# Interleaving the next slice's normalization with the scan chunks in an RWKV and mixture-of-experts layer

## The edit

`prework` is cut into four parts: cast and square (`pre_cast`), moments (`pre_maux`), normalization and key mix (`pre_normk`), value mix (`pre_mixv`). Instead of standing together ahead of the four scan chunks of a slice, one part stands behind each chunk. On ScalarE the reciprocal deviation of the next slice (`emit_rstd`) moves from ahead of the first reciprocal of the denominator (`emit_rden`) to behind the second one. No instruction is added or removed.

```diff
--- before.py
+++ after.py
@@ -191,18 +191,22 @@
                 VS.do(lambda: v.memset(Q_ch[:, :, 0:1], 0.0))
                 VS.do(lambda: v.memset(ones_b[:], 1.0), "setup")
 
-                def prework(sp):
+                def pre_cast(sp):
                     ssl = slice(sp * SCW, (sp + 1) * SCW)
                     if sp >= 1:
                         v.wait_ge(s_pe, MS(f"t:SQ1_{sp - 1}"))
                     v.wait_ge(s_dx2[sp % 2], 16 * (sp // 2 + 1))
                     VS.do(lambda ssl=ssl: v.tensor_copy(xb[:], acc[:, :, ssl]), f"xb{sp}")
                     VS.do(lambda: v.tensor_tensor(xsq[:], xb[:], xb[:], OP.mult), f"xsq{sp}")
+
+                def pre_maux(sp):
                     v.wait_ge(s_pe, MS(f"t:SQ1_{sp}"))
                     VS.do(lambda: v.tensor_scalar_mul(m1_sb[:], pb[0][:], 1.0 / C))
                     VS.do(lambda: v.tensor_tensor(tA[:], m1_sb[:], m1_sb[:], OP.mult))
                     VS.do(lambda: v.scalar_tensor_tensor(pb[2][:], pb[1][:], 1.0 / C, tA[:], OP.mult, OP.subtract))
                     VS.do(lambda: v.tensor_scalar_add(pb[2][:], pb[2][:], EPS), f"var1_{sp}")
+
+                def pre_normk(sp):
                     v.wait_ge(s_sc, MS(f"s:rstd1_{sp}"))
                     if sp >= 1:
                         VS.do(lambda: v.tensor_copy(ln1x[:, :, 0:1], ln1x[:, :, SCW:SCW + 1]))
@@ -221,12 +225,17 @@
                         VS.do(lambda cc=cc: v.scalar_tensor_tensor(
                             mx[:, cc, :], xsq[:, cc, :], TMK(cc), ln1x[:, cc, 0:SCW], OP.mult, OP.add))
                     VS.ms[f"v:mixk{sp}"] = VS.v
+
+                def pre_mixv(sp):
                     for cc in range(CC):
                         VS.do(lambda cc=cc: v.scalar_tensor_tensor(
                             mxb[:, cc, :], xsq[:, cc, :], TMV(cc), ln1x[:, cc, 0:SCW], OP.mult, OP.add))
                     VS.ms[f"v:mixv{sp}"] = VS.v
 
-                prework(0)
+                pre_cast(0)
+                pre_maux(0)
+                pre_normk(0)
+                pre_mixv(0)
                 for s_ in range(NSC):
                     ssl = slice(s_ * SCW, (s_ + 1) * SCW)
                     v.wait_ge(s_pe, MS(f"t:MAT{4 * s_ + 0}"))
@@ -250,8 +259,6 @@
                     for od in range(CC):
                         VS.do(lambda od=od: v.tensor_copy(v_sb[:, od, :], pb[od][:]))
                     VS.ms[f"v:vevac{s_}"] = VS.v
-                    if s_ + 1 < NSC:
-                        prework(s_ + 1)
                     for l in range(4):
                         ksl = slice(l * L, (l + 1) * L)
                         v.wait_ge(s_sc, MS(f"s:ea{s_}_{l}"))
@@ -274,6 +281,15 @@
                         VS.do(lambda: v.tensor_tensor(w1[:], w1[:], e_t[:], OP.mult))
                         VS.do(lambda ksl=ksl: v.tensor_tensor(
                             sry[:, :, ksl], srl[:, :, ksl], w1[:], OP.mult), f"sry{s_}_{l}")
+                        if s_ + 1 < NSC:
+                            if l == 0:
+                                pre_cast(s_ + 1)
+                            elif l == 1:
+                                pre_maux(s_ + 1)
+                            elif l == 2:
+                                pre_normk(s_ + 1)
+                            else:
+                                pre_mixv(s_ + 1)
                 sN = NSC - 1
                 v.wait_ge(s_pe, MS(f"t:MAT{4 * sN + 3}"))
                 for od in range(CC):
@@ -322,10 +338,12 @@
                         SS.do(lambda od=od: s.activation(srl[:, od, :], pb[od][:], AF.Exp, scale=-1.0),
                               f"sigread_{s_}" if od == CC - 1 else None)
                     SS.ms[f"s:sig{s_}"] = SS.v
+                    emit_rden(s_, 0)
+                    emit_ea(s_, 1)
+                    emit_rden(s_, 1)
                     if s_ + 1 < NSC:
                         emit_rstd(s_ + 1)
-                    emit_rden(s_, 0)
-                    for l in range(1, 4):
+                    for l in range(2, 4):
                         emit_ea(s_, l)
                         emit_rden(s_, l)
```

## What the kernel has to compute

```python
xx = jnp.concatenate([jnp.zeros_like(x[:, :1]), x[:, :-1]], axis=1)      # x is layernorm(input)
xk = x * time_mix_k + xx * (1.0 - time_mix_k)                            # xv, xr alike
k = jnp.einsum('btc,dc->btd', xk, W_key)                                 # v, r alike
sr = jax.nn.sigmoid(r)
# per channel, a scan over time (log-space form of p <- e^w p + e^k v, q <- e^w q + e^k):
#   y = (p + e^(u+k) v) / (q + e^(u+k))
wkv = _wkv(-jnp.exp(time_decay), time_first, k, v)
x = x_in + jnp.einsum('btc,dc->btd', sr * wkv, W_output)
...
# then a second layernorm, 15 routed experts (top 2 of 16, the last is the identity)
# and a shared expert gated by a causal convolution of width 3:
for e in range(E - 1):
    y = jax.nn.silu(flat @ expert_gate_w[e]) * (flat @ expert_up_w[e]) @ expert_down_w[e]
    routed = routed + combine[:, e:e + 1] * y
```

## Baseline

| | us |
|---|---|
| median of two runs | 2979.24 (2967.53 to 2990.95) |
| the profiled execution's own time | 2962.51 |
| span of its slowest core (core 1) | 2960.8 |
| spans of the eight cores | 2951.5 to 2960.8 |
| TensorE matmul busy | 1869.4 (63%) |
| VectorE busy | 1278.8 (43%) |
| ScalarE busy | 326.9 (11%) |
| chain that ended last | TensorE 51%, VectorE 9% |

### Profiler output for the unedited kernel

The page is one execution under the profiler, slowest core; times in us unless marked ns, Lnnn a source line. Parts: engine busy times, 40 slices in busy tenths (PEclk is TensorE's granted clock), DMA queues, the critical chain, the costliest instruction groups (busy, mean ns, idle before and its releaser), DMA issues.

```text
span 2960.8 us, 21639 instructions; the slowest of 8 cores (2951.5 to 2960.8 us)
## 1 busy us (share of the span) xinstructions
PE 1869.4 (63%) x7648; PEld 783.3 (26%) x7648; DVE 1278.8 (43%) x1772; ACT 326.9 (11%) x551; POOL 67.9 (2%) x88
## 2 busy tenths in 40 slices
PE   3522522522403259878878878878888888888785
PEld 1200200200101033333333333333333333333332
DVE  5375176175365562234424424424424424434433
ACT  0211211112220000010010010010010010010000
POOL 0000000000001000000000000000000000000000
PEclk7765766765756679989989889889898889889887
DMA  7601600700506200021321311212212213213103
GB/s 149 108 0 17 97 0 8 106 0 0 85 0 90 38 17 8 1 36 15 50 30 20 46 24 31 37 29 35 36 25 39 36 16 49 36 15 50 29 1 114
DMA packets 69194, 112.77 MB, mean 38 GB/s; under 512 B 2480, under 2 KB 37312, under 8 KB 68048
## 3 DMA queue, kind: packets, MB, share of 16 engines
q0 software_dynamic: 63856, 94.50, 21.9%
q1 hardware_dynamic: 5232, 16.91, 1.8%
HBM read 197.28 MB, written 8.52 MB: 70 GB/s over the span
## 4 chain that ended last, share of the span: by engine, by line
PE 51%; DVE 9%; issue 2%; ACT 1%; DVEq 0%; DMA 0%; ACTq 0%; POOLq 0%
PE pc L682 18%; PE pc L708 15%; PE pc L696 14%; DVE h L751 4%; DVE sg L750 4%; PE pc L647 2%; PE pc L666 1%; ACT sg L780 1%; PE pc L655 1%; DVE acc L724 1%; DVE h L721 1%; DVE acc L759 0%; DVE h L733 0%; DVEq L36 0%; DMA cb<-comb_dram 0%
## 5 line engine op out<-in xcount | busy, mean ns | idle before, releaser
L682 PE MATMUL pc<-ln2x,wsl 128*128 128x512 bf16 x1920 | 519.4, 437 | 190.9 <-ACT sg L780 189.9
L708 PE MATMUL pc<-h,wsl 128*128 128x512 bf16 x1920 | 461.4, 404 | 100.6 <-DVE h L751 99.9
L750 DVE TENSOR_TENSOR sg<-sg,pc 128x512 f32<-128x512 f32 x240 | 165.0, 687 | 822.0 <-PE pc L696 803.0
L696 PE MATMUL pc<-ln2x,wsl 128*128 128x512 bf16 x1920 | 427.6, 379 | 0.0
L759 DVE TENSOR_TENSOR acc<-acc,pc 128x512 f32<-128x512 f32 x480 | 330.2, 688 | 182.7 <-PE pc L708 144.2
L682 PEld LDWEIGHTS pc<-ln2x,wsl 128*128 128x128 bf16 x1920 | 206.1, 109 | 503.1 <-issue 341.3
L780 ACT ACTIVATE sg<-pc 128x512 f32<-128x512 f32 x240 | 143.3, 597 | 1522.0 <-PE pc L682 1015.8
L351 PE MATMUL pb<-sry,wsla 128*128 128x512 bf16 x256 | 64.3, 418 | 362.4 <-DVE k_sb L236 267.5
L708 PEld LDWEIGHTS pc<-h,wsl 128*128 128x128 bf16 x1920 | 190.3, 103 | 371.7 <-issue 191.7
L696 PEld LDWEIGHTS pc<-ln2x,wsl 128*128 128x128 bf16 x1920 | 187.6, 98 | 230.2
L351 PE MATMUL pb<-mx,wsla 128*128 128x512 bf16 x512 | 128.1, 417 | 127.0 <-DVE mx L221 100.7
(11 more groups left out here) (119 smaller groups left out, 918.1 us busy)
## 6 DMA issues: line engine op xcount, KB each, us to landing
wsl<-gw POOLq DMA_DIRECT2D x15, 1024.0 KB, 10.3
wsl<-uw POOLq DMA_DIRECT2D x15, 1024.0 KB, 10.8
wsl<-dw POOLq DMA_DIRECT2D x15, 1024.0 KB, 10.9
acc<-x SPq DMA_DIRECT2D x4, 2048.0 KB, 25.0
wsla<-wk POOLq DMA_DIRECT2D x4, 2048.0 KB, 18.6
wsla<-wv POOLq DMA_DIRECT2D x4, 2048.0 KB, 18.7
wsla<-wr POOLq DMA_DIRECT2D x4, 2048.0 KB, 29.2
wsla<-wo POOLq DMA_DIRECT2D x4, 2048.0 KB, 17.8
```

The costliest lines, as they stand in the source:

```text
L682: inst = t.matmul(pc4[tc][:], slot_ap(3 * e)[:, kc, ocI * 128:(ocI + 1) * 128], ln2x[:, kc, 2 + tc * 512: 2 + (tc + 1) * 512], start=(kc = ...
L696: inst = t.matmul(pc4[4 + tc][:], slot_ap(3 * e + 1)[:, kc, ocI * 128:(ocI + 1) * 128], ln2x[:, kc, 2 + tc * 512: 2 + (tc + 1) * 512], sta ...
L708: inst = t.matmul(pc4[(oc % 2) * 4 + tc][:], slot_ap(3 * e + 2)[:, kcI, oc * 128:(oc + 1) * 128], h[:, kcI, tc * 512:(tc + 1) * 512], star ...
L750: VS.do(lambda sl=sl, tc=tc: v.tensor_tensor(sl[:], sl[:], pc4[4 + tc][:], OP.mult))
```

## Timing with the edit

The kernel now needs 2.7% less time.

The changed kernel takes 2889.84 us (median of 11 runs) against 2966.61 us (median of 10 runs) on the same chips: ratio 0.9734, 95% interval 0.9708 to 0.9760.

What follows compares the result with a forecast made beforehand. VectorE's chain from slice to slice was taken to bound the attention stage; 25.5 us less idle in each of three rounds made 76 us, giving 2903 from the median or 2886 from the profiled execution; predicted 2893 us, range 2870 to 2918.

Steps and rivals of the forecast that it cites:

- The path runs through VectorE: Attention stage: VectorE, not TensorE, carries the chain between 512-column slices, so all idle time removed there is time gained.
- Idle time per round: VectorE's waits in one attention round: from 33.5 + 1.2 + 1.6 + 16.0 = 52.3 us to 19.7 + 0.5 + 6.6 = 26.8.
- the wait behind chunk 0: VectorE, after a chunk's first part, idles 19.7 us until the sigmoid and the denominator's reciprocal are done.
- The gain: Attention stage: 25.5 us less per round, 76 us over the three rounds of four that have prework.
- The later key product: TensorE: starts some 45 us later, at about 437, done by 454, ten before VectorE wants it at 464.
- The way to a slower kernel: Experts behind attention, 2200 us: clock 0.82 instead of 0.86 costs 107 us more, giving 3000 us; chance of slower 0.03.
- The sigmoid ahead of the first denominator: ScalarE in each round: the denominator's reciprocal comes only behind the sigmoid (358.4) and 2.3 us of its own; VectorE waits.
- The time itself: Whole kernel: 2893 us, range 2870 to 2918; chance 0.77 of faster by over 2%, 0.20 within 2%.

## Looking back

### Why the prediction was right

The main cause: in three of the four slices of the attention stage, VectorE now runs the first part of a scan chunk, some 15 us of work that needed nothing new, in time in which it stood idle before. It does so while TensorE makes the receptance product; then it waits 19.8 to 21.6 us, for the sigmoid that follows and the denominator's reciprocal. Before, it stood idle 33.5 to 33.8 us for the next slice's moments, whose matmuls need the PSUM banks that ScalarE empties with the sigmoid. With this move alone (the whole preparation of the next slice right behind chunk 0) the kernel took 2920.5 and 2918.7 us, against 2888.6 with the whole change and 2961.9 to 2967.2 before, and the three rounds (a round runs from one slice's key eviction to the next one's) shortened by 40.7 us of 71.4. The rest needs the parts spread between the chunks: the moments' matmuls then end unseen behind chunk 1, the reciprocal deviation behind chunk 2, and the exponentials of chunk 3 behind the normalization (those of chunk 1 are hidden either way). The two gains aren't merely added. Spreading alone, with the moments still first, saved 19.3 us, and 40.7 + 19.3 is 60, not 71.4: the remaining waits for moments (5.6 to 6.1 us a round when the preparation follows chunk 0 in one piece) vanish only when both are done. They are 17.4 us in all. Against that, each step alone hid 16.0 us of the waits for exponentials, both together 26.2 and not 32.0, which takes 5.8 us back.

Point by point:

- The path runs through VectorE, and all of the saved idle time is saved time: right. Its waits for moments, exponentials, deviation and denominators fell by 73.5 us up to the last key eviction, and the rounds up to there by 71.4. The same held in the other kernels: 41.7 against 40.7 with the whole preparation behind chunk 0, 20.1 against 19.3 with only the spreading and the moments still first (154.3 us of waits).
- Idle time per round was to fall from 52.3 to 26.8 us: nearly. In round 2 the changed kernel waited 20.46 + 0.55 + 6.69 = 27.7, and 0.36 more than usual once for a denominator; in round 1, 21.61 + 0.55 + 6.69 = 28.9; in round 3, 19.77 + 0.54 + 6.68 = 27.0. The term that was undersized is the wait behind chunk 0, put at 19.7 from round 2 of the kernel before. In the changed kernel's round 2 the chunk's first part took 15.2 us, not the 15.6 of that round before, which held a gap of 0.46 us between two scans, and the receptance product ahead of the sigmoid took 16.78 us, not 16.45; in round 1 that product took 17.08 us against 15.44 before.
- The gain was to be 25.5 us a round, 76 in all. It was 23.9, 21.7 and 25.8 on the slowest core, and 73.8 between the spans, with 2.6 us in the stretch that the change doesn't touch. The sum held products of fixed length, and that is where the rest went: the output, value and receptance products, which are on the path (round 1 has no output product), together took 1.5, 3.3 and 0.4 us longer in the three rounds than before, and with these added back the gains are 25.4, 25.0 and 26.3. The largest of these differences is the output product of round 2, 18.96 us against 16.67. On the other seven cores the three rounds saved 74.7 to 82.8 us.
- The later key product costs nothing: right. In round 2 it was done at 431.9 and wanted at 442.6, the ten us foreseen; it started 112.2 us behind the end of the value eviction, where it had started 63.2 us behind it before.
- The way to a slower kernel, a lower clock behind the attention stage, wasn't taken: 0.85 in both for the 2245 us from the last key eviction to the end.
- The sigmoid ahead of the first denominator was said to be what VectorE waits for after the change: right. With one of its three activations left out in the changed kernel, 5.4 us less of them in each slice, the waits for denominators in the three rounds fell from 73.0 to 56.5 us, and the kernel took another 19 us less.
- The time itself, 2893 us, stood between 2903 (from a median of 2979.2 before) and 2886 (from 2962.5). The later median before was 2966.6; less 76 that is 2890.6, and 2889.8 was measured. That it is so close is luck in part: the rounds of the slowest core gave 71.4, and the stretch behind them 2.6 that nothing in the prediction accounts for.

PSUM — Partial Sum Buffer in the Trainium skill, section Engine vs sequencer instructions, says that the queues of ScalarE and VectorE are strict FIFO. The trace agrees: ScalarE starts the reciprocal deviation at 370.66 and only then, at 372.00, the exponentials of chunk 2, though what these need from VectorE was done at 367.3; that order makes some 4.6 us of the 6.7 us wait of chunk 2 (an estimate: 372.0 less 367.4).

What stays open: whether placing the reciprocal deviation behind the exponentials of chunk 2 would take those 4.6 us away wasn't tried. The move of the deviation on ScalarE has no run of its own, and can't have one: ahead of the first denominator it would wait for moments that VectorE makes only behind that denominator. And the largest wait that is left is one the change doesn't touch: 29.2 and 28.6 us in rounds 2 and 3 for the value product, of which TensorE itself waits 19.2 us for the value weights, whose load waits in the program for the output product; no run tried to load them earlier.

### What to carry to other kernels

When an engine waits long for a result that another must first make room for, look for work on it that is already ready and put that ahead of the wait, then cut the rest into parts of the size of its other waits; count the gain as the sum of waits before minus those that remain in the new order, each in-order queue replayed with measured durations. Replayed so, three rounds came out at 76 us and measured 71.4 on the slowest core. Check that what is delayed in exchange (here the key product, by 49 us) still has slack.

### What the runs showed of the hardware

A product of 64 matmuls of 512 columns, always the same work, took from 15.3 to 19.0 us, by the granted clock in it, and its length didn't follow the idle time ahead of it. The key product of slice 1 and the output product behind it, then the same two one slice later, in the changed kernel (stretch and length, busy us, and the granted clock third from the right):

```profile
211.41:229.60 18.19, 18.19 (x64) 7.15 (x64) 14.70 (x24) 2.12 (x2) 0.00 (x0) 0.76 0.00 1
243.54:262.50 18.96, 18.96 (x64) 7.31 (x64) 5.97 (x8) 4.28 (x9) 0.00 (x0) 0.73 0.00 1
...
416.54:431.92 15.38, 15.38 (x64) 6.48 (x64) 12.84 (x22) 1.09 (x2) 0.00 (x0) 0.91 0.00 1
449.02:465.20 16.18, 16.18 (x64) 6.67 (x64) 5.96 (x8) 4.28 (x9) 0.00 (x0) 0.86 0.00 1
```

and before the change the output product that answers to the one of 18.96 us:

```profile
267.15:283.82 16.67, 16.67 (x64) 6.83 (x64) 5.97 (x8) 4.27 (x9) 0.00 (x0) 0.84 0.01 1
```

Length times clock is 13.8 to 14.0 us in all five. Stretches inside these two output products, first of the changed kernel, then of the kernel before:

```profile
243.54:248.54 5.00, 5.00 (x12) 1.73 (x13) 4.46 (x6) 3.98 (x9) 0.00 (x0) 0.50 0.00 0
250.00:262.50 12.50, 12.50 (x48) 4.99 (x46) 0.24 (x1) 0.00 (x0) 0.00 (x0) 0.81 0.01 1
...
267.15:272.15 5.00, 5.00 (x12) 1.77 (x13) 4.46 (x6) 3.98 (x9) 0.00 (x0) 0.50 0.00 0
273.00:283.80 10.80, 10.80 (x51) 4.70 (x48) 0.75 (x1) 0.00 (x0) 0.00 (x0) 1.00 0.01 2
```

TensorE had been idle 13.9 us ahead of the output product that took 18.96 us, and 88.4 us ahead of the one that took 16.67. Both start at 0.50, which is 1.2 GHz of the full 2.4. TensorE: Matmul & The Clock Gate in the Trainium skill, section What's actually happening, has the idle engine at 1.2 GHz and activity releasing it. The trace agrees for the start of these products, 0.50 for the first 5 us of both.

What makes the one of 18.96 us long is what follows: the clock rises to 0.81 and not to 1.00. On the slowest core of the changed kernel the three longest products, which run between 99 and 263 us, have this 0.81 in them, and every later product up to 724 us rises to 1.00. The other three kernels of the experiments show 0.81 in the same part of the run on their slowest core, the kernel before doesn't, and within the changed kernel cores 0 and 1 show it there and core 2 doesn't. No run here shows what brings it.

The products on the path are two in round 1 and three in the others, and their lengths together moved by 0.4 to 3.3 us a round between the two kernels without any change to them.
